# First token tile's norm before the keys on VectorE, second tile's high and low parts straight from PSUM, and two retrieval steps reordered

## The diff under test

The norm's gains (`sg`) are now fetched ahead of the keys' weights. VectorE scales the first tile's tokens before it touches the keys, and makes the first tile's low part between the keys' high and low part. The second tile's high and low part are made by ScalarE and VectorE from PSUM, as the first tile's were, and no longer by GpSimd from `yT`; the second tile's `yT` is written after the third's and fourth's. The idle transposes ahead of the first keys are 9 and 3, with a wait on the keys' high part between, where there were 10. In step `r == 1` the silu of retrieval goes ahead of the tanh, and in the steps of `X_AT` the low part of retrieval goes between the second chunk's momentum and update.

```diff
             window_in(0, 0, 1)
+            sp.dma_start(sg[:, :], store_g).then_inc(sg_in, 16)
             sp.dma_start(keys_raw[0][:, 0, :], in_rows[:, 0, 0:GW]).then_inc(k_in[0], 16)
-            sp.dma_start(sg[:, :], store_g).then_inc(sg_in, 16)
...
-                pool.wait_ge(yT_set, tile_of(n) + 1)
+                pool.wait_ge(yT_set, max(PRE, tile_of(n) + 1))
...
-                pool.wait_ge(pool_cur, 2 * load - 1)
+                pool.wait_ge(pool_cur, 2 * load - 3)
...
-            load_cur(1)
             pool.wait_ge(small_in, 16 * 5)
...
-            def first_columns():
+            def first_columns(t):
-                act.wait_ge(yt_done, 1)
-                nc.scalar.activation(cur_v[0][0], bank[4][:, 0:KD * P].rearrange("p (k n) -> p k n", k=KD), ACT.Copy).then_inc(cur_high, 1)
+                act.wait_ge(yt_done, t + 1)
+                nc.scalar.activation(cur_v[t][0], bank[4 + t][:, 0:KD * P].rearrange("p (k n) -> p k n", k=KD), ACT.Copy).then_inc(cur_high, 1)
...
             keys_columns(0)
-            columns(*XGROUPS[1])
+            first_columns(1)
+            columns(2, PRE)
+            act.wait_ge(cur_low, 2)
+            columns(1, 2)
             silu(0)
...
-                if n < LAST:
+                if r == 1:
+                    hidden_out(n + 1)
+                    retrieve_x(r - 1)
+                    slope_tanh(n + 1)
+                elif n < LAST:
                     silu(n + 1)
-                if r >= 1:
+                if r > 1:
                     retrieve_x(r - 1)
...
+            normalise(0, *XGROUPS[0])
             dve.wait_ge(sg_in, 16)
             dve.wait_ge(k_in[0], 16)
             keys_high(0, 0)
-            normalise(0, *XGROUPS[0])
+            first_columns_low(0)
             keys_low(0, 0)
-            first_columns_low()
...
-            for k in range(KD):
-                values_high(0, k)
+            values_high(0, 0)
+            first_columns_low(1)
+            values_high(0, 1)
             for k in range(KD):
                 values_low(0, k)
...
                     retrieve_norm(r - 1)
                     updates(n, hg, 0, 0)
+                    momentum(n, hg, 0, 1)
+                    retrieve_low(r - 1)
+                    updates(n, hg, 0, 1)
                 else:
                     scan(n, hg, 0, 0)
                     if r >= 1:
                         retrieve_norm(r - 1)
-                scan(n, hg, 0, 1)
-                if r >= 1:
-                    retrieve_low(r - 1)
+                    scan(n, hg, 0, 1)
+                    if r >= 1:
+                        retrieve_low(r - 1)
...
-                if load == 0:
-                    pe.wait_ge(cur_low, 1)
+                if load < 2:
+                    pe.wait_ge(cur_low, load + 1)
                 else:
-                    pe.wait_ge(pool_cur, 2 * load)
+                    pe.wait_ge(pool_cur, 2 * load - 2)
...
             tokens_to_columns(*XGROUPS[0])
-            keep_clock(unused, 10)
+            keep_clock(unused, 9)
+            pe.wait_ge(k_high, 1)
+            keep_clock(unused, 3)
             keys(0)
```

More of the change, by code:

```diff
@@ L485, in columns @@
                     nc.scalar.activation(yT_v[:, :, t * P:t * P + rows], src, ACT.Copy).then_inc(yT_set, 1)
-            def first_columns():
-                act.wait_ge(yt_done, 1)
-                nc.scalar.activation(cur_v[0][0], bank[4][:, 0:KD * P].rearrange("p (k n) -> p k n", k=KD), ACT.Copy).then_inc(cur_high, 1)
+            def first_columns(t):
+                act.wait_ge(yt_done, t + 1)
+                nc.scalar.activation(cur_v[t][0], bank[4 + t][:, 0:KD * P].rearrange("p (k n) -> p k n", k=KD), ACT.Copy).then_inc(cur_high, 1)
             token_squares(0)
-            first_columns()
+            first_columns(0)
             act.wait_ge(cur_low, 1)
@@ L521, in silu, with hidden_out @@
             def silu(n):
+                hidden_out(n)
+                slope_tanh(n)
+            def hidden_out(n):
                 act.wait_ge(pe_h1, n + 1)
@@ L525, in silu, with slope_tanh @@
                 nc.scalar.activation(a1[n % 2][:, :], b_h1[:, :], ACT.Silu).then_inc(act_a1, 1)
+            def slope_tanh(n):
                 if n > 0:
@@ L788, in values_low, with first_columns_low @@
                                                in1=wkv_v[0][:, k, c].bitcast(F32), op0=ALU.mult, op1=ALU.subtract).then_inc(v_low, 1)
[L790 to L793, removed]
+            def first_columns_low(t):
+                dve.wait_ge(cur_high, t + 1)
+                nc.vector.tensor_tensor(cur_v[t][1], bank[4 + t][:, 0:KD * P].rearrange("p (k n) -> p k n", k=KD),
+                                        cur_v[t][0].bitcast(F32), ALU.subtract).then_inc(cur_low, 1)
             def chunk_logits_out(t0, t1):
@@ L1227, in logits @@
             def logits(t):
-                pe.wait_ge(yT_set, t + 1)
+                pe.wait_ge(yT_set, max(PRE, t + 1))
                 for k in range(KD):
```

## What the kernel has to compute

```python
ss = rmsnorm(seq, store_norm_g)
kv = ss @ w_kv                                  # keys and values, 8 heads of 128
grads = vmap(grad(chunk_loss))(mem_ws, keys, lr, values)
momentum = assoc_scan(mom_gate, -grads)
updates = assoc_scan(1 - decay, momentum)
q = rmsnorm(seq, retrieve_norm_g)[shifted] @ w_q
x = q @ (mem_w0 + updates[0])
vals = silu(x) @ (mem_w1 + updates[1])          # retrieval
out = (rmsnorm(vals) * (mh_gamma + 1) * gate) @ w_combine
x = layernorm(x + out); x = layernorm(x + fp4_ffn(x))
```

## Where the time went without the edit

| | before |
|---|---|
| median of three runs | 285.69 us (285.22 to 286.32) |
| the profiled execution | 287.36 us |
| span of its slowest core (core 5) | 285.6 us |
| spans of all its cores | 280.1 to 285.6 us |
| PE busy | 270.9 us (95%) |
| DVE busy | 226.3 us (79%) |
| ACT busy | 142.9 us (50%) |
| POOL busy | 80.9 us (28%) |

### Profiler output for the unedited kernel

The page is one execution under the profiler, slowest core; times in us unless marked ns, Lnnn a source line. Parts: engine busy times, 40 slices in busy tenths (PEclk is TensorE's granted clock), DMA queues, the critical chain, the costliest instruction groups (busy, mean ns, idle before and its releaser), DMA issues.

```text
span 285.6 us, 5572 instructions; the slowest of 8 cores (280.1 to 285.6 us)
## 1 busy us (share of the span) xinstructions
PE 270.9 (95%) x2088; PEld 239.7 (84%) x2088; DVE 226.3 (79%) x529; ACT 142.9 (50%) x352; POOL 80.9 (28%) x113
## 2 busy tenths in 40 slices
PE   6789999999999999899999999999999999997993
PEld 6678999999999999788999898989899986775662
DVE  0537689688778695598979989898975989999985
ACT  2374748978775671735163343526335342525430
POOL 3171102101102001051635615173352535320112
PEclk9797999999999999999999999999999999999998
DMA  6899400100000000000000000000000000000002
GB/s 128 195 258 332 162 2 13 63 0 0 2 2 0 3 2 0 2 0 2 0 2 1 2 0 2 0 2 1 2 1 2 0 2 0 2 1 0 0 0 76
DMA packets 8250, 9.04 MB, mean 32 GB/s; under 512 B 1888, under 2 KB 6688, under 8 KB 8224
## 3 DMA queue, kind: packets, MB, share of 16 engines
q1 hardware_dynamic: 8224, 8.69, 10.8%
HBM read 8.17 MB, written 0.52 MB: 30 GB/s over the span
## 4 chain that ended last, share of the span: by engine, by line
PE 73%; DVE 13%; issue 5%; ACT 3%; DMA 2%; POOL 2%; SPq 0%; POOLq 0%; DVEq 0%; ACTq 0%
PE bank L1264 15%; PE bank L1330 10%; PE bank L1297 8%; PE bank L1303 5%; PE bank L1309 5%; PE bank L1363 4%; PE bank L1351 4%; PE bank L1280 4%; PE bank L1400 3%; PE bank L1388 3%; PE bank L1374 3%; PE bank L1416 3%; DMA sg<-L_attn_store_norm_g 2%; DVE U L997 2%; DVE mom L981 2%
## 5 line engine op out<-in xcount | busy, mean ns | idle before, releaser
L414 POOL TENSOR_TENSOR W<-U,w 128x512 f32<-128x512 f32 x32 | 41.2, 1289 | 33.2 <-DVE U L997 33.2
L997 DVE SCALAR_TENSOR_TENSOR U<-U,gates,mom 128x256 f32<-128x256 f32 x64 | 32.8, 552 | 0.0
L1264 PE MATMUL bank<-wkv_high,cur_high 128*128 128x512 f32 x64 | 28.6, 447 | 1.3 <-POOL cur_low L390 0.8
L388 POOL CAST cur_high<-yT 128x256 fp32r<-128x256 f32 x11 | 5.1, 459 | 84.2 <-PE bank L1264 56.6
L981 DVE SCALAR_TENSOR_TENSOR mom<-mom,gates,bank 128x256 f32<-128x256 f32 x64 | 27.6, 471 | 0.4 <-PE bank L1400 0.4
L1264 PE MATMUL bank<-wkv_low,cur_high 128*128 128x512 f32 x64 | 25.8, 402 | 0.0
L1264 PE MATMUL bank<-wkv_high,cur_low 128*128 128x512 f32 x64 | 25.7, 402 | 0.0
L1416 PE MATMUL bank<-wgu,raw_gate 128*128 128x320 f32 (+1 forms) x64 | 20.7, 464 | 0.6 <-ACT raw_gate L564 0.6
L396 POOL TENSOR_TENSOR vrs<-vss,neghalf 128x4 f32<-128x4 f32 x8 | 8.7, 1083 | 42.2 <-DVE vss L872 42.2
L549 ACT ACTIVATE W<-kk,token_weight 128x128 f32<-128x128 f32 x64 | 20.0, 388 | 0.0
L1022 DVE SCALAR_TENSOR_TENSOR dh<-dsl,bank 128x512 f32<-128x512 f32 x12 | 8.2, 687 | 12.4 <-PE bank L1309 12.4
(11 more groups left out here) (188 smaller groups left out, 683.8 us busy)
## 6 DMA issues: line engine op xcount, KB each, us to landing
W<-L_attn_w_kv SPq DMA_DIRECT2D x2, 512.0 KB, 7.7
mom<-L_attn_w_combine SPq DMA_DIRECT2D x1, 1024.0 KB, 12.4
wq<-L_attn_w_q SPq DMA_DIRECT2D x1, 1024.0 KB, 14.0
raw_down<-L_ffn_w_down SPq DMA_DIRECT2D x1, 704.0 KB, 10.2
raw_gate<-L_ffn_w_gate SPq DMA_DIRECT2D x1, 640.0 KB, 8.8
raw_up<-L_ffn_w_up SPq DMA_DIRECT2D x1, 640.0 KB, 10.0
W<-L_attn_w_kv SPq DMA_DIRECT2D x2, 256.0 KB, 6.3
wgu<-window SPq DMA_DIRECT2D x1, 512.0 KB, 6.3
```

The costliest lines, as they stand in the source:

```text
L414: nc.gpsimd.tensor_tensor(W_v[:, h:h + 2, c, :], u, w01[:, None, :].broadcast_to([P, 2, 2 * DH]), ALU.add).then_inc(pool_W, 1)
L997: nc.vector.scalar_tensor_tensor(out=u_new, in0=u_old, scalar=gates_v[:, H + h, chunk:chunk + 1], in1=mom_v[:, h, :], op0=ALU.mult, op1=AL ...
L1264: ins = mm(dst[:, :], cur_v[load % 2][x][:, k, :], w[y][:, k, c0:c0 + GW], start=(k == 0 and j == 0), stop=(stop and k == KD - 1 and j == ...
```

## Measured

New time over old: 0.9953, so close to no change.

The changed kernel took 284.92 us (median of 14 runs, 283.38 to 306.27) where the kernel before took 286.33 us beside it (median of 14 runs). The ratio is 0.9953, with a 95% interval of 0.9932 to 0.9974: about 1.3 us less, between 0.7 and 1.9. (In the run of 306.27 us two cores of one die had a mean granted clock of 0.89 and 0.90; the ratio leaves such runs out.) Of the two profiled executions, the one of before took 287.36 us with a slowest span of 285.6 us, the one of after 284.32 us with 282.4 us. These two slowest cores differ by 3.2 us, which overstates the change: core 5 of before had two stretches at the lower clock, core 0 of after has one, apart from the last microseconds of each.

The account below looks back on a forecast made before the run. TensorE, busy for 95% of the span, was taken to set the end, so its idle time counts; 0.5 + 0.75 + 0.8, about 2.05 us, plus 0.25 us for the clock, made 283.4 us, range 281.9 to 285.3.

Parts of the forecast that it names:

- 0.8 us for this part: Retrieval: earlier low part and silu win about 0.8 of TensorE's 1.3 us waits; part returns as later tanh and update.
- The predicted 0.5 us for VectorE's first work: First 11 us: norm before the weights land removes 0.35 + 0.29 us of VectorE's series; 0.5 us counted.
- The new order of the two transfers: Start: keys' transfer now issued behind the gains; counted as nothing.
- The predicted 0.75 us for the second tile: Second tile's projection: nearly all its 0.77 us wait for GpSimd's low part goes, 0.75 us.
- ready before TensorE asks: Second tile: low part made by ScalarE and VectorE from PSUM should be ready before TensorE needs it; 0.75 us.
- into time in which it waited anyway: Second tile: VectorE's values work moves back a little, into time in which it waited anyway; no size given.
- The 0.25 us for a clock that falls less: Granted clock, 0.50 from 10.0 to 12.7 us: earlier transposes and less idling may keep some at full clock; 0.25 us.
- the 0.75 us for the start and the clock: Start of the kernel: 0.5 us from VectorE's earlier norm, and 0.25 us from some time staying at full clock.
- The slower end that was feared most: First 20 us's gains taken up behind them, later clock fall costing about 1.5 us more: 287.2 us; slower by over 0.5%: 0.07.

Follow-up runs that it names:

- the first part alone: Kernel before with gains fetched ahead of keys' weights, first tile's norm and low part earlier, idle transposes 9 and 3; ratio 0.9999 (0.9981 to 1.0018).

## Review

### Why the prediction was right in one part and wrong in the sum

The change made the kernel 1.3 us faster (0.7 to 1.9), where 2.3 us were forecast. The main cause of the measured 1.3 us is retrieval. With the two retrieval changes alone (the silu ahead of the tanh, the low part ahead of an update) the ratio was 0.9976 (0.9952 to 1.0000), and the mean span of the eight cores fell by 0.81 us; the way between the ninth and the last of VectorE's output gradients fell from 113.9 to 113.2 us on every core. Before, TensorE waited 0.9 us for the low part, in steps 11 and 15, and 0.4 us for the silu in step 9. Those 1.3 us are gone, and some came back as new waits: 0.3 us for a momentum, 0.2 us more for `dh`, 0.3 us for a silu in step 12. The prediction said 0.8 us for this part, with a part coming back behind the later tanh and update: right in mechanism, and in size as far as the runs tell. That the sum fits so well is in part luck, as the 0.5 us of step 15 lies behind the last output gradient, where the way to the end was 56.8 us before and after: that wait won nothing.

The predicted 0.5 us for VectorE's first work (the norm ahead of the keys, the first tile's low part between the keys' high and low part) is the step that failed. That part alone, with its transfers and idle transposes (below: the start's part), had a ratio of 0.9999 (0.9981 to 1.0018) and 0.05 us less mean span. The prediction took the series of VectorE's work on one core, core 5, as what TensorE waits for on all of them. On core 5 the first half of the keys' weights landed at 7.6 us; over 24 cores of three profiles with the old start, it landed by 5.5 us on 16. On late cores the part does what was said: from the keys' high part to the first layer's product takes 5.84 us in place of 7.09 (means of 10 and 8 cores; of the old ones, four had a fall of the clock in that stretch, and three of the other four took 6.5 us). On early cores it takes 6.92 in place of 6.89 us: VectorE now stands up to 1.7 us in the wait for ScalarE's high part, which comes behind the tile's transposes and 22 idle ones, and holds the keys' low part behind it; the second half of the keys is begun 0.84 us behind its landing in place of 0.56 us. With the first tile's low part moved behind the keys' low part again, the four cores with early keys began the second half 0.02 to 0.35 us behind its landing, and the first layer's product started 4.94 us behind that landing in place of 5.31 us. The Trainium skill, in "PSUM — Partial Sum Buffer", section "Engine vs sequencer instructions", says that VectorE's queue is strictly first in, first out; the trace agrees, with 1.61 us of standing on a core whose next instruction, the keys' low part, needed nothing more.

The new order of the two transfers (the norm's gains ahead of the keys' weights) was counted as nothing, and that failed as well, as far as the runs can tell. Behind the gains, the keys' halves landed at 6.2 and 7.6 us on average over 24 cores, against 5.4 and 7.1 us over 24 cores with the old order. Not quite all of that is lost, as in the old order VectorE had to wait for the gains, which landed 0.3 us behind the first half: it began on the keys at 6.4 us on average, against 5.7 us. With the start's part kept and the keys fetched first, the mean span fell by 0.40 us in place of 0.05 us, but the ratio of 0.9984 (0.9961 to 1.0007) leaves it open.

The predicted 0.75 us for the second tile (its low part from VectorE and PSUM in place of GpSimd) was about half true. Alone, that part had 0.38 us less mean span, with a standard error of 0.15 us, and in the time nothing clear: the ratio was 0.9997 (0.9970 to 1.0025). Where the values' weights landed by 12.7 us, the projection came 0.85 us behind the first layer's product (before, 1.4 to 1.5 us on 9 of 16 cores and 1.6 to 2.1 us on the others). Where they landed at 13.2 us or later, VectorE, which was given the low part behind its wait for those weights, held the projection back to 2.35 to 2.59 us. With the low part ahead of that wait it was 0.84 to 0.85 us on all eight cores, and the whole kernel's mean span another 0.31 us less (standard error 0.19 us). That the low part would be "ready before TensorE asks" missed the wait for a transfer that stands ahead of it in VectorE's own order; that VectorE's values work moves "into time in which it waited anyway" was true, but what VectorE waited for was then put in front of the low part.

The 0.25 us for a clock that falls less didn't show in the time. The early fall did go: the granted clock fell to half (1.2 GHz) within the first 10 us on 4 of 24 cores with the old start, and on none of the 24 with the new one. But a fall about 20 us in is more frequent and stayed: 12 of the 24 cores with the old start had one, 7 of the 24 with the new one. Over all runs, a mean clock under 0.9925 can serve as the mark of a fall (in the eight profiles it missed 5 of the 25 cores with a fall and marked none without). It marks 89 of 248 spans of before and 29 of 104 of the changed kernel; with the start's part alone, in the three orders that were run, 58 of 288, where the kernel before had 161 of 432 beside them. So falls became rarer, clearly so with the start's part alone. Marked spans were 1.5 to 1.6 us longer (283.27 against 281.76 us before); by this estimate the rarer falls are worth some 0.1 us of mean span in the whole change and 0.25 us with the start's part alone. But the slowest core, which sets the time, was still mostly a marked one: in 28 of 31 runs before and in 9 of 13 after, and in a tenth it stood level with one. And the unmarked spans with the start's part alone were no shorter than before's, 281.90 against 281.76 us, which is the failed step again.

So of the 2.3 us predicted, by mean span 0.8 us came as said, some 0.4 of 0.75 us came on the second tile, and of the 0.75 us for the start and the clock 0.05 us came. The slower end that was feared most, a gain taken up again behind the start with 1.5 us of clock on top, did not happen.

### What to carry to other kernels

The slowest core of one profile need not be the typical core; here it wasn't: when a stage waits for transfers, read all cores' landings before pricing a wait from one of them. When work is moved to an engine with a fixed order, ask what else in that queue waits ahead of it and behind it; here the work that was to end a wait of TensorE was held in VectorE by a wait for a transfer or for ScalarE. A stage that goes by no transfer (retrieval) gave the same gain on all eight cores, and there the waits of one trace were enough.

### What the runs showed of the hardware that had not been expected

The same 256 KB transfer (the first half of the keys' weights), issued at 1.16 us on every core, landed anywhere from 4.0 to 7.6 us in one profile of before; issued at 1.63 us, from 4.8 to 7.7 us in the changed kernel. That spread is larger than the whole effect that was looked for.

GpSimd's cast of a tile took 0.92 us beside VectorE's low parts of the values, where the median of its eleven is 0.40 us; timeline of core 2 with the first part alone (the norm and the first tile's low part earlier, the second tile still by GpSimd):

```profile
13.16 1.54 DVE L787 SCALAR_TENSOR_TENSOR wkv_low<-W,minus_sg,wkv_high 128x512 fp32r<-128x512 f32 x2
13.24 0.92 POOL L388 CAST cur_high<-yT 128x256 fp32r<-128x256 f32 x1 [2.06 <-ACT yT L485]
14.24 1.05 POOL L390 TENSOR_TENSOR cur_low<-yT,cur_high 128x256 fp32r<-128x256 f32 x1
```

So there GpSimd's parts of the second tile fell beside VectorE's values work, and on that core the projection waited 1.23 us for them. The Trainium skill, in "SBUF — State Buffer", section "Terms", has VectorE and GpSimd arbitrate for one pair of ports, locked for a whole instruction; the longer cast agrees with that, though no run here isolates it.
